# A selective-scan layer: the prologue that normalises the first eight tiles is rearranged

**Profiler page.** The page is one execution under the profiler, slowest core; times in us unless marked ns, Lnnn a source line. Parts: engine busy times, 40 slices in busy tenths (PEclk is TensorE's granted clock), DMA queues, the critical chain, the costliest instruction groups (busy, mean ns, idle before and its releaser), DMA issues.

```text
span 2775.0 us, 62217 instructions; the slowest of 8 cores (2754.9 to 2775.0 us)
## 1 busy us (share of the span) xinstructions
PE 2200.0 (79%) x20096; PEld 1436.7 (52%) x20096; DVE 2462.6 (89%) x1578; ACT 2081.3 (75%) x2538; POOL 1741.4 (63%) x1368
## 2 busy tenths in 40 slices
PE   2677777777688888888778888888878888888868
PEld 2354555555455555555445555555545555555533
DVE  1697998899989999999989999999898999999956
ACT  4677887778578888888768888888867888888822
POOL 0655554554566676677687666776677777766652
PEclk9898998989689999999889999999989999999989
DMA  6589999887889999999969999999968999989974
GB/s 141 103 140 173 159 163 155 140 140 129 169 178 183 179 188 171 196 192 189 194 131 197 195 186 188 194 186 178 196 150 173 189 181 188 183 180 172 169 189 125
DMA packets 1116235, 474.25 MB, mean 171 GB/s; under 512 B 1049296, under 2 KB 1055696, under 8 KB 1115728
## 3 DMA queue, kind: packets, MB, share of 16 engines
q1 hardware_dynamic: 1093424, 394.17, 76.7%
q0 software_dynamic: 22496, 76.10, 11.4%
HBM read 207.74 MB, written 57.44 MB: 96 GB/s over the span
## 4 chain that ended last, share of the span: by engine, by line
PE 28%; DVE 18%; issue 17%; DMA 13%; POOL 10%; ACT 9%; SPq 4%; DVEq 1%; ACTq 0%; POOLq 0%
DVE hb L945 17%; PE pM_t L551 10%; PE pX_b L516 5%; POOL hb L1058 3%; PE pY_t L536 3%; DMA hT_c<-hb 3%; DMA xres<-x 3%; SPq L346 3%; PE pM_t L627 3%; PE pX_a L516 2%; DMA hT_b<-hb 2%; ACT dA_d L805 2%; DMA hT_d<-hb 1%; PE pM_t L585 1%; PE pY_t L544 1%
## 5 line engine op out<-in xcount | busy, mean ns | idle before, releaser
L1058 POOL TENSOR_TENSOR hb<-hb,Cbc 128x1024 bf16<-128x1024 bf16 x256 | 547.7, 2139 | 491.5 <-DVE carry L952 402.2
L945 DVE TENSOR_TENSOR_SCAN hb<-dA_b,carry,pX_b 128x1024 bf16<-128x1024 f32 x192 | 448.2, 2334 | 41.9 <-PE pX_b L516 21.3
L945 DVE TENSOR_TENSOR_SCAN hb<-dA_c,carry,pX_a 128x1024 bf16<-128x1024 f32 x192 | 447.7, 2332 | 40.5 <-PE pX_a L516 23.8
L945 DVE TENSOR_TENSOR_SCAN hb<-dA_a,carry,pX_a 128x1024 bf16<-128x1024 f32 x192 | 446.5, 2325 | 24.5 <-DMA hT_a<-hb 8.0
L945 DVE TENSOR_TENSOR_SCAN hb<-dA_d,carry,pX_b 128x1024 bf16<-128x1024 f32 x192 | 447.8, 2332 | 7.0 <-ACT dA_d L805 6.4
L551 PE MATMUL pM_t<-xnT,wx 128*128 128x512 bf16 x1024 | 297.7, 431 | 4.2 <-DMA wx<-Wx 2.8
L551 PE MATMUL pM_t<-xnT,wz 128*128 128x512 bf16 x1024 | 271.0, 400 | 0.4 <-DMA wz<-h_Wz 0.4
L516 PE MATMUL pX_a<-BD,dtuT_b 128*128 128x128 bf16 x2048 | 165.7, 227 | 112.7 <-DVE hb L945 95.6
L516 PE MATMUL pX_b<-BD,dtuT_b 128*128 128x128 bf16 x2048 | 172.4, 232 | 98.3 <-DVE hb L945 96.7
L516 PE MATMUL pX_b<-BD,dtuT_a 128*128 128x128 bf16 x2048 | 165.8, 227 | 105.3 <-DVE hb L945 103.9
L516 PE MATMUL pX_a<-BD,dtuT_a 128*128 128x128 bf16 x2048 | 160.9, 223 | 80.5 <-DVE hb L945 69.8
(11 more groups left out here) (209 smaller groups left out, 5603.4 us busy)
## 6 DMA issues: line engine op xcount, KB each, us to landing
ygt<-h_yg SPq DMA_DIRECT2D x28, 512.0 KB, 4.8
xres<-x POOLq DMA_DIRECT2D x28, 512.0 KB, 6.4
wo_a<-h_WoU SPq DMA_DIRECT2D x25, 512.0 KB, 4.7
wo_b<-h_WoU SPq DMA_DIRECT2D x25, 512.0 KB, 4.8
wo_c<-h_WoU SPq DMA_DIRECT2D x25, 512.0 KB, 4.6
wo_d<-h_WoU SPq DMA_DIRECT2D x25, 512.0 KB, 5.1
wo_e<-h_WoU SPq DMA_DIRECT2D x25, 512.0 KB, 4.7
wo_f<-h_WoU SPq DMA_DIRECT2D x25, 512.0 KB, 5.2
```

The lines of the kernel that those rows point to most:

```text
L945: vector.tensor_tensor_scan(out=hb[:, hb_of(g), :], data0=dA[g % NE][:], data1=pXt[g % 2][:], initial=first, op0=ALU.mult, op1=ALU.add).th ...
L1058: gpsimd.tensor_tensor(out=h, in0=h, in1=Cbc[:, k, :], op=ALU.mult).then_inc(gH, 1)
```

**Starting point.**

- median of 3 runs: 2791.24 us (2770.37 to 2810.95)
- the profiled execution: 2776.54 us; span of its slowest core 2775.0 us
- VectorE (DVE) busy: 2462.6 us, 89%
- TensorE (PE) busy: 2200.0 us, 79%
- ScalarE (ACT) busy: 2081.3 us, 75%
- GpSimd (POOL) busy: 1741.4 us, 63%
- granted clock of the cores: 0.923 to 0.930

**Reference program.**

```python
xn = layernorm(x)
xs, z, B, C, dt = split(xn @ W_in.T)             # 2048, 2048, 16, 16, 64 columns
u  = silu(causal_conv4(xs) + conv_b)             # per channel, along the sequence
dt = softplus(dt @ W_dt.T + b_dt)
h[t] = exp(dt[t] * A) * h[t-1] + dt[t] * B[t] * u[t]      # 2048 channels x 16 states
y[t] = sum_n(h[t] * C[t]) + u[t] * D
o  = xn + (y * silu(z)) @ W_out.T
out = x + layernorm(o) * ln_g + ln_b + (xn @ CB.T) * (SCB / 127) + bias
```

**Change tried.**

- **Loads.** Each of the eight tiles has its own input and output buffer (memory that later steps use), and ScalarE's queue issues all eight loads at the start.
- **Statistics.** VectorE takes the sum (`tensor_reduce`), ScalarE the sum of squares; VectorE runs one tile ahead of its normalisation. ScalarE takes `ln_small` of tile i-2 between the two halves of tile i. Two small Exp per tile are made once for all tiles, behind the loop.
- **Stores.** C's last rows are gathered in SBUF and stored once; the stores of xnT move into steps 0 to 7.
- **First products.** For step 0, dt, x, convolution and softplus are worked in halves of 512 positions, the first half inside the tile loop; softplus stands ahead of silu. The additions and products that GpSimd did for step 0 go to VectorE, between its BD masks.
- **Step 1 and CD.** The x projection of step 1 is done whole in pass -1. CD's matrices 0 to 3 are built in pass -1, the others in parts during step 0, where all twelve stood together at its start.

```diff
@@ sync (DMA queue)
             for i in range(NTB):
                 sync.wait_ge(vXN, i + 1)
-                sync.dma_start_transpose(out=xnT[:, :, tok(i)], in_=xn_of(i)[:]).then_inc(qT[i % 2], 16)
-                if i + 2 < NTB:
-                    sync.dma_start(out=xin_of(i)[:], in_=x[tok(i + 2), :]).then_inc(qX1[i % 2], 16)
-                T_wait(sync, i)
-                sync.dma_start(out=h_xnT[:, :, tok(i)], in_=xnT[:, :, tok(i)]).then_inc(qXS[0], 16)
-                if i >= 1:
-                    sync.wait_ge(aSM, i)
-                    sync.dma_start(out=h_C_of(i - 1), in_=Cev).then_inc(qCS, 16)
+                if i >= 2:
+                    T_wait(sync, i - 2)
+                sync.dma_start_transpose(out=xnT[:, :, tok(i)], in_=xn0[i]).then_inc(qT[i % 2], 16)
...
+                    if n == 6 and 0 <= s < NTB:
+                        sync.dma_start(out=h_xnT[:, :, tok(s)], in_=xnT[:, :, tok(s)]).then_inc(qXS[0], 16)
@@ tensor
+            for i in range(NTB):
+                if i >= 4:
+                    tensor.wait_ge(aSM, i - 3)
+                ln_small(i)
+                if i == 3:
+                    weights_wait("x", 0)
+                    project("x", 0, 0, range(NK))
+                if i == 6:
+                    first_dt(0)
+                    first_conv(0)
+            project("x", 0, 1, range(NK))
+            first_dt(1)
+            first_conv(1)
...
+                    if n == 8 and s == -1:
+                        weights_wait("x", 1)
+                        tensor.wait_ge(aU, 1)
+                        project("x", 1, 0, range(NK))
+                    if n == 15 and s == -1:
+                        tensor.wait_ge(aU, 2)
+                        project("x", 1, 1, range(NK))
@@ scalar
+            for i in range(NTB):
+                scalar.dma_start(out=xin0[i][:], in_=x[tok(i), :]).then_inc(qXP[i], 16)
...
-                stats(xin_of(i)[:], st, i, xn_of(i)).then_inc(aST, 1)
+                scalar.activation(out=ut[1][:], in_=xin0[i][:], func=AF.Square, accum_out=s_[:, 1:2]).then_inc(aST, 1)
+                if i >= 2:
+                    ln_small(i - 2)
+                if i == 6:
+                    take_x(0, 0)
                 scalar.wait_ge(vTI, i + 1)
...
+            ln_small(NTB - 2)
+            scalar.wait_ge(vC, 3)
+            first_softplus(0)
             ln_small(NTB - 1)
+            take_x(0, 1)
+            first_softplus(1)
...
+            take_u(0)
@@ vector
+                vector.tensor_reduce(out=s_[:, 0:1], in_=xin0[i][:], axis=mybir.AxisListType.X, op=ALU.add).then_inc(vR0, 1)
+                if i >= 1:
+                    normalise(i - 1)
...
-            for n in range(NS):
+            for h in range(2):
+                vector.wait_ge((aPU, aFR)[h], 1)
+                vector.wait_ge((aPD, aDT)[h], 1)
+                vector.tensor_tensor(out=dt[0][:, halves[h]], in0=dt[0][:, halves[h]], in1=dtu[:, halves[h]], op=ALU.add).then_inc((vP, gDT)[h], 1)
+                if h == 0:
+                    vector.wait_ge(aSM, NTB)
+                    vector.wait_ge(vM, 1)
+                    for n in range(4):
+                        build_BD(0, n)
+            for n in range(4, 11):
+                build_BD(0, n)
+            for h in range(2):
+                vector.wait_ge((vP, gDT)[h], 1)
+                vector.wait_ge(aU, h + 1)
+                vector.tensor_tensor(out=dtu[:, halves[h]], in0=dt[0][:, halves[h]], in1=ut[0][:, halves[h]], op=ALU.mult).then_inc((vP, gDTU)[h], 1)
+            for n in range(11, NS):
                 build_BD(0, n)
@@ gpsimd
                 if s == 0:
-                    build(0, 0, NT)
+                    build(0, 4, 6)
...
+                if s == -1:
+                    wx_load(1)
...
+                if s == 0:
+                    build(0, 6, 8)
...
+                if s == 0:
+                    build(0, 8, 9)
...
+                if s == -1:
+                    gpsimd.wait_ge(gDTU, 1)
+                    build(0, 0, 4)
-                if more:
+                if more and p >= 1:
...
+                if s == 0:
+                    build(0, 9, NT)
```

More of the change, by code:

```diff
@@ L96, in build_nc @@
         qWT = sem("qWT")
+        qXP = [sem("qXP" + c) for c in "abcdefgh"]
+        pP, aP, aPD, aPU, vR0 = [sem(n) for n in ("pP", "aP", "aPD", "aPU", "vR0")]
+        vP = sem("vP")
         A_neg = sb("A_neg", [128, NJ * NS], F32)
@@ L219, in h_C_of, with c_stored @@
             return h_C[i // NTB][:, tok(i % NTB)]
[L221 to L225, removed]
+        xin0 = [ff, xres, rr, lng] + dA
+        xn0 = [hb[:, k, :] for k in range(5)] + [sz[0][:], sz[1][:], xn[:]]
+        stp = [st, st2]
+        ln_banks = [pXt[0][:, 0:512], pXt[0][:, 512:1024], pXt[1][:, 0:512], pXt[1][:, 512:1024]]
         def x1_wait(eng, i):
             if i < NTB:
-                eng.wait_ge(qX1[i % 2], 16 * (i // 2 + 1))
+                eng.wait_ge(qXP[i], 16)
             else:
                 eng.wait_ge(qX1[2], 16 * (i - NTB + 1))
+        def c_stored(tiles):
+            return 16 * (tiles - NTB + 1)
         def T_wait(eng, i):
@@ L298, in _ @@
         def _(sync):
[L299 to L306, removed]
+            consts = [(ysb[:, 0:128], ident), (A_neg[:], A_logr), (convw[:], convw_c), (convb[:], convb_c),
+                      (bdt[:], bdt_c), (ysb[:, 128:128 + NJ], D_c)]
+            for dst, src in consts:
+                sync.dma_start(out=dst, in_=src).then_inc(qC, 16)
             for i in range(NTB):
                 sync.wait_ge(vXN, i + 1)
-                sync.dma_start_transpose(out=xnT[:, :, tok(i)], in_=xn_of(i)[:]).then_inc(qT[i % 2], 16)
-                if i + 2 < NTB:
-                    sync.dma_start(out=xin_of(i)[:], in_=x[tok(i + 2), :]).then_inc(qX1[i % 2], 16)
-                T_wait(sync, i)
-                sync.dma_start(out=h_xnT[:, :, tok(i)], in_=xnT[:, :, tok(i)]).then_inc(qXS[0], 16)
-                if i >= 1:
-                    sync.wait_ge(aSM, i)
-                    sync.dma_start(out=h_C_of(i - 1), in_=Cev).then_inc(qCS, 16)
+                if i >= 2:
+                    T_wait(sync, i - 2)
+                sync.dma_start_transpose(out=xnT[:, :, tok(i)], in_=xn0[i]).then_inc(qT[i % 2], 16)
+                if i == 4:
+                    sync.wait_ge(qWx, 16)
+                    sync.dma_start(out=h_Wx[0].rearrange("p (k c) -> p k c", c=128), in_=wx[:]).then_inc(qWxs, 16)
             sync.wait_ge(aSM, NTB)
-            sync.dma_start(out=h_C_of(NTB - 1), in_=Cev).then_inc(qCS, 16)
+            sync.dma_start(out=h_C[0], in_=xnTt[0:4, :, :].rearrange("p k t -> p (k t)")).then_inc(qCS, 16)
             def cbc_load(w, k):
-                sync.wait_ge(qCS, 16 * NTB * (w + 1))
+                sync.wait_ge(qCS, c_stored(NTB * (w + 1)))
                 if w >= 1:
@@ L427, in _ @@
                         sync.dma_start(out=h_xnT[:, :, tok(i)], in_=xnTt[:]).then_inc(qXS[1], 16)
-                    if n == 3:
+                    if n == (12 if s == -1 else 3):
                         wx_keep(s + 2)
+                    if n == 6 and 0 <= s < NTB:
+                        sync.dma_start(out=h_xnT[:, :, tok(s)], in_=xnT[:, :, tok(s)]).then_inc(qXS[0], 16)
                     if n == 4 and kind1 == "x":
@@ L438, in _ @@
                         sync.wait_ge(pZ, 2 * s + 4)
+                        sync.wait_ge(qXS[0], 16 * NTB)
                         sync.wait_ge(qXS[1], 16 * NTB * (w + 1))
@@ L484, in _ @@
             tensor.wait_ge(qCW, 32)
-            tensor.wait_ge(vC, 1)
             def ln_small(i):
                 src = xnT[:, :, tok(i)] if i < NTB else xnTt[:]
-                ps = (M0, M1)[i % 2] if i < NTB else M1
+                ps = ln_banks[i % 4] if i < NTB else M1
                 T_wait(tensor, i)
@@ L498, in ln_small @@
                 ins.then_inc(pLN, 1)
[L500 to L504, removed]
             def do_X(g):
@@ L587, in half_tile, with first_dt, first_conv @@
                         ins.then_inc(pOU, 1)
+            def first_dt(h):
+                tensor.wait_ge(aSM, 4 * h + 4)
+                tensor.matmul(pYt[:, h * 512:(h + 1) * 512], Wdt[0:64, 0:128], dtp[0:64, h * 512:(h + 1) * 512],
+                              start=True, stop=True).then_inc((pP, pDT)[h], 1)
+            def first_conv(h):
+                tensor.wait_ge(gK, 1)
+                tensor.wait_ge(aXS, h + 1)
+                for k in range(4):
+                    ins = tensor.matmul((M0, M1)[h], kdiag[:, k, :], xs[:, h * 512 + k:h * 512 + k + 512], start=(k == 0), stop=(k == 3))
+                ins.then_inc(pCV, 1)
+            for i in range(NTB):
[11 more added lines that the diff above has]
+            first_conv(1)
             for s in range(-1, NSTEP):
@@ L595, in _ @@
                 more = p < NSTEP
-                kind1, p1 = first_phase(s)
+                kind1, p1 = first_phase(s) if s >= 0 else (None, None)
                 kind2, p2 = later_phase(s)
```

(117 more changed lines are left out.)

4 lines of the change are left out of this document (removed).

**Estimate beforehand.** The prediction took VectorE's scans to bound the steady part, so prologue savings come off the end almost whole. From 2791 us it took 16 (tile loop), 10 (last tile to first scan) and zero (step 0): 2765 us, between 2738 and 2792.

**Effect.** The kernel now needs 0.9% less time.

The changed kernel took 2758.29 us (median of 19 runs) against 2787.32 us for the kernel before (19 runs); the ratio is 0.991, 95% interval 0.9883 to 0.9936, or 18 to 33 us, 25 us in the middle.

The account below looks back on a forecast made before the run.

Parts of the forecast that it names:

- The scan chain is the bound: Steady part: VectorE's scans follow with hardly a gap, so time saved before the first scan comes off the end almost whole.
- First term: Tile loop: first tile a little later, then 4.5 instead of 5.9 us each; last normalised at about 46, not 61.8: 16 us.
- counter-case: Deferred stores and spread CD builds make first steps' transposes late, eight loads slow first tiles; 2800 us, no separate chance given.
- Second term: From the last normalised tile to the first scan: 36 us before, 26 us expected, a gain of 10.
- Third term: Step 0: CD builds spread, but scans hardly waited for them; moved xnT stores add little DMA; counted as zero.

**Why the prediction was right, and where its steps were wrong.**

**The main cause.** The kernel is 25 us faster (0.991, interval 0.9883 to 0.9936) because the first scan starts 26.3 us earlier (99.8 to 73.5 us, mean of the cores) and the spread builds of the CD matrices keep that gain in step 0; scans follow one another from there. Three parts, by the start of step 1: with the rearranged tile loop and its order of DMAs alone it comes at 129.0 us instead of 139.4 (10.4 us); with the CD builds spread as well at 118.3 (10.7 more); with the part behind the last tile in halves and with VectorE's products at 110.2 (8.1 more). The ratios follow in the same order, 0.9961, 0.9922 and 0.991, but their intervals overlap, so that the split rests on the traces; and it depends on the order in which the parts are added: with the other parts in place, the spread builds are worth 12.2 us instead of 10.7.

**The scan chain is the bound, so that what is saved ahead of it comes off the end: held.** The lead was 29.2 us at step 1 and still at step 4, and 25 us (18 to 33) are measured at the end. Differences of a few microseconds do not show there: with step 0's products on GpSimd the first scan came 4.9 us later and the last scan 3.7 us earlier than in the changed kernel, in one profile each. Whether some 2 us of the lead are given back to the stores of xnT that moved into steps 0 to 7 stays open. From step 1 to step 8 the kernel before needed 280.4 us, and the seven kernels with moved stores 280.3 to 285.3 us, 282.8 in the mean.

**First term, the tile loop, 16 us from a first tile a little later and 4.5 instead of 5.9 us for each: the sum was near by luck, and it does not follow from its parts.** Seven tiles at 1.4 us less each give 10 us, and a later first tile takes from that. The last tile came 13.4 us earlier. The first tile did not come later but 11.1 us earlier (10.5 instead of 21.6 us): its load, seventh in SyncE's queue behind six constants before, is the first on ScalarE's queue, and landed at 5.8 instead of 16.3 us (means over the cores). The seven tiles behind it took 39.8 us in place of 42.1, only 2.3 less, though single tiles now take 3.8 us (31.4 to 50.3 for five): the first transpose landed 15.67 us after its issue, beside six of the eight loads of x, and nothing was normalised from 14.8 to 31.4 us. With the loads issued three at first and the rest behind transposes, that stretch ended at 23.1 us and the first scan came 7.5 us earlier still. The prediction let the loads run ahead and had them slow the first tiles only in its counter-case; what they do to a transpose was no part of its sum. It also priced the second statistics pass as a part of the gain: with both passes on ScalarE again the first scan moved by 1.3 us.

The Trainium skill, DMA: Bandwidth & Descriptors, section "Queues, rings and completion order", says that a DMA engine takes turns between its queues a packet at a time. The trace agrees: the DMA queues of the changed kernel, 12 to 23 us (packets, MB, share of the time of 16 engines), got nearly the same number of packets through, 421 to 492, though those of the third are small. By their bytes the three are the queues of the loads of x, of the weights, and of SyncE's constants and transposes:

```profile
q10 hardware_dynamic: 489, 1.76, 54.6%
q0 software_dynamic: 421, 0.76, 44.4%
q1 hardware_dynamic: 492, 0.04, 8.5%
```

So small packets got no more turns than the large ones beside them, and the transpose came through when the last load had landed (27.5 us and 26.8 us, the latter from an issue at 6.20 and 20.6 us). In its own queue four small constants stood ahead of it, the last of them landed at 23.9 us. No run moves them alone, so how much of the 15.67 us is their share stays open.

**Second term, from the last tile to the first scan, 36 to 26 us: right in kind, mis-sized by 3 us.** It measured 36.1 to 23.1. With the old order behind the last tile put back it was 31.2, so that halves, softplus ahead of silu and VectorE's products are worth 8 us. Of the other 4.9 us, 3.8 came from a store and a load that left the path (the stretch between the last transpose and the projection, in which C's store stood, is 1.5 us shorter, and the transpose of dt·u takes 3.1 instead of 5.4 us, means over the cores); the rest is not accounted for. The masks ahead of the products cost little: the products ended 2.3 us behind silu (66.75 and 69.09 us on core 2), 0.75 us of which is their own work. But the reason given for VectorE, a short product instead of 2.13 us on GpSimd, was not the one that counts. With half products on GpSimd the transpose behind them was issued only 0.3 us later, and the first scan came 4.9 us later, as the masks beside GpSimd's work took 19.87 instead of 9.88 us.

**Third term, step 0, counted as zero because scans hardly waited for the CD builds: wrong.** Step 0 became 2.9 us shorter (39.6 to 36.7), and that was the smaller part. With all twelve builds together at its start and everything else as changed, step 0 took 49.1 us, so that 12.4 us would have gone back. It is true that scans waited little before: step 0 took 39.6 us, 2.9 more than now. But its length already hung on the builds, as the chain that ended last, of the kernel before, shows (start, duration, what):

```profile
94.26 9.79 POOL CD L1041 x6
...
105.48 4.04 POOL CD L1041 x3
...
111.09 3.77 POOL CD L1041 x2
```

In three kernels with all twelve builds in one row, step 0 ended 22.4 to 22.5 us behind the last of them. What the builds cost is therefore set by when they begin: 5.2 us ahead of the first scan in the kernel before, 4.2 us behind it with all twelve at the start of step 0 in the new order, where a weight load in front of them waits for step 1's x projection. In the tile loop alone they began 1.5 us behind it, and step 0 took 46.5 us; on core 2 GpSimd had waited 4.27 us for a store that the new order of SyncE's queue makes late. So GpSimd's waits, and with them these delays, come from the order of queue and projection; what an early first scan alone would do, no run shows.

**The sum.** 2765 us was forecast and 2758.29 measured, and 26 us of gain against 25 (18 to 33). The forecast subtracted from a median of three runs, 2791 us; nineteen runs give 2787.32. The parts measured are 13.4, 13.0 and 2.9 us, 29.3 together at the start of step 1, where 16, 10 and 0 were forecast. The total is near because errors cancelled: the unforeseen early start against the unforeseen stall of the transposes inside the first term, and its being too high by 2.6 us against the second and third, too low by 3 and 2.9. Of the strongest counter-case, the eight loads did slow the early tiles (tile 2 was normalised at 31.4 us), after the early start had paid for it; that the deferred stores make the transposes of the first steps late is not shown.

**What to carry to other kernels.**

When a prologue is rearranged, look at where the work of a side engine begins against the first step: work that began in time becomes the next stall when something new stands in front of it, and the spreading of that work is worth what it would cost in the new order, not in the old one. Look also at what the first load stands behind in its queue: here it landed 10.5 us earlier when it was issued first, on another queue. Issue as many loads as the first tiles need and no more where transfers of many small packets, on which engines wait, follow on the same DMA engines (7.5 us at the first scan here; at the end of the kernel it was not resolved). Before a short operation is moved to another engine, look at what runs there and beside it: here the place of the CD builds against the masks counted for more than the product's own duration.

**What the runs showed of the hardware.**

**VectorE and GpSimd slow each other on operations with two inputs in SBUF.** The masks of the kernel with products on GpSimd, minimum, median and maximum in ns:

```profile
L994 DVE TENSOR_TENSOR BD<-diagm,Bt_a x16: 677/895/2395, 58.4 to 75.8; 128x512 int32<-128x512 int32 x16
```

In the changed kernel, where at most one build runs beside the masks, they take 679 to 692 ns. There it is GpSimd that loses. Its first build, beside five masks, and the whole timeline of GpSimd, after:

```profile
L1128 POOL TENSOR_TENSOR CD<-identb,Ct_a x1: 4633/4633/4633, 69.2 to 69.2; 128x1024 bf16<-128x1024 bf16 x1
```

```profile
69.24 10.24 POOL L1128 TENSOR_TENSOR CD<-identb,Ct_a 128x1024 bf16<-128x1024 bf16 x4 [6.63 <-DVE dtu L1013]
...
81.17 3.77 POOL L1128 TENSOR_TENSOR CD<-identb,Ct_a 128x1024 bf16<-128x1024 bf16 x2
```

The build beside the masks took 4.63 us and ended 1.8 us behind the last of them. The others took 1.9 us each beside scans, which read one input from PSUM and kept their 2.26 to 2.29 us. The Trainium skill, GPSIMD Engine Reference, section "Specifications", says that GpSimd's SBUF interfaces are shared with VectorE and contend with its instructions in a 2-port mode or with two SBUF inputs; the trace agrees for the masks (0.68 us beside no build or one that gave way, 2.4 us beside builds) and for the scans, which have one SBUF input and were not slowed.

**How long a DMA transpose takes depends on what shares the DMA engines.** One of 256 KB took 3.1 us undisturbed, 5.6 us beside one weight load, 9.2 us beside two loads of x and four of weights, and 15.7 us beside six loads of x and the four of weights; in the last two cases small constants stood ahead of it in its own queue, and their share was not separated.
